# Weighted sums of a cross-attention kernel: both halves of a group in one PSUM bank, two banks in turn

**Trace summary.** The page is one execution under the profiler, slowest core; times in us unless marked ns, Lnnn a source line. Parts: engine busy times, 40 slices in busy tenths (PEclk is TensorE's granted clock), DMA queues, the critical chain, the costliest instruction groups (busy, mean ns, idle before and its releaser), DMA issues.

```text
span 1430.6 us, 44411 instructions
## 1 busy us (share of the span) xinstructions
PE 1276.2 (89%) x17040; PEld 962.6 (67%) x17040; DVE 979.8 (68%) x2468; ACT 653.7 (46%) x1652; POOL 762.2 (53%) x637
## 2 busy tenths in 40 slices
PE   7689979999998999899899989988997899999991
PEld 6467748776865877676687767766766566666660
DVE  5367846877588688667868875887783456666661
ACT  4245523544344355334434533443441357777670
POOL 3454534654455655355566535565335237787773
PEclk8989989999999999999999999999999879999995
DMA  7373641111101111010121101012000639999984
GB/s 215 96 212 99 157 76 36 33 31 29 29 22 41 49 41 37 12 40 25 35 58 33 34 18 42 23 31 63 28 2 23 192 81 223 227 220 221 208 187 90
DMA packets 124786, 118.70 MB, mean 83 GB/s; under 512 B 37566, under 2 KB 114594, under 8 KB 124594
## 3 DMA queue, kind: packets, MB, share of 16 engines
q1 hardware_dynamic: 108017, 98.54, 25.5%
q0 software_dynamic: 15696, 16.74, 7.0%
q10 hardware_dynamic: 880, 0.82, 0.2%
HBM read 83.35 MB, written 32.66 MB: 81 GB/s over the span
## 4 chain that ended last, share of the span: by engine, by line
PE 32%; DVE 26%; DMA 13%; issue 12%; SPq 7%; POOL 5%; ACT 4%; DVEq 1%; POOLq 0%; ACTq 0%
PE ps L1237 19%; PE ps L1335 11%; DMA moe_sum<-eo,xe 7%; DVE ps L1018 6%; DVE pt L1077 3%; ACT probs L779 3%; DVE neg_max L1033 2%; POOL pt_lo L617 2%; DMA wd<-in_ed_t 2%; DVE ps L1060 2%; DVE ut_lo L1069 2%; DVE row_inv L1049 2%; POOL moe_sum L702 2%; DMA raw<-in_ctx_rows 2%; SPq L460 1%
## 5 line engine op out<-in xcount | busy, mean ns | idle before, releaser
L617 POOL TENSOR_TENSOR pt_lo<-pt,pt_hi 128x1536 bf16<-128x1536 f32 (+1 forms) x104 | 311.5, 2995 | 342.0 <-ACT pt_hi L759 339.3
L1237 PE MATMUL ps<-pt_hi,c_hi 128*128 128x256 f16 (+1 forms) x1152 | 324.3, 282 | 45.9 <-DVE ut_lo L1069 45.9
L1237 PE MATMUL ps<-pt_lo,c_hi 128*128 128x256 bf16 (+1 forms) x1152 | 323.7, 281 | 0.0
L1237 PE MATMUL ps<-pt_hi,c_lo 128*128 128x256 f16 (+1 forms) x1152 | 323.6, 281 | 0.0
L779 ACT ACTIVATE probs<-ps,neg_max 128x361 f32<-128x361 f32 x400 | 219.5, 562 | 218.6 <-DVE neg_max L1033 218.6
L1335 PE MATMUL ps<-ct_hi,q_hi 128*32 128x361 f16 x3200 | 264.8, 320 | 23.4 <-ACT probs L779 19.5
L1077 DVE STREAM_TRANSPOSE pt<-probs 128x1536 f32<-128x1536 f32 (+1 forms) x104 | 176.8, 1700 | 140.7 <-POOL pt_lo L617 88.5
L1335 PE MATMUL ps<-ct_lo,q_hi 128*32 128x361 bf16 x3200 | 263.9, 319 | 0.0
L1335 PE MATMUL ps<-ct_hi,q_lo 128*32 128x361 f16 x3200 | 263.7, 319 | 0.0
L759 ACT ACTIVATE pt_hi<-pt 128x1536 f16<-128x1536 f32 (+1 forms) x104 | 148.7, 1430 | 197.3 <-DVE pt L1077 197.3
L702 POOL DMA_INDIRECT moe_sum<-eo,xe x128 | 194.3, 1518 | 79.7 <-issue 32.9
(11 more groups left out here) (173 smaller groups left out, 2521.8 us busy)
## 6 DMA issues: line engine op xcount, KB each, us to landing
wgu<-in_egu_t SPq DMA_DIRECT2D x64, 352.0 KB
xn_rows<-row SPq DMA_DIRECT2D x15, 802.5 KB
raw<-in_ctx_rows SPq DMA_DIRECT2D x376, 32.0 KB, 1.8
raw<-in_ctx_cols SPq DMA_DIRECT2D x64, 180.5 KB, 2.3
xe<-xn_rows SPq DMA_DIRECT2D x64, 150.6 KB
wd<-in_ed_t SPq DMA_DIRECT2D x64, 88.0 KB
wd<-in_ed_t SPq DMA_DIRECT2D x64, 64.0 KB
n_hi<-in_wv_t SPq DMA_DIRECT2D x2, 1024.0 KB, 6.0
```

The costliest lines, as they stand in the source:

```text
L617: nc.gpsimd.tensor_tensor(pt_lo[g % 2][:, :, off:off + m], pt[:, :, 0:m], pt_hi[g % 2][:, :, off:off + m], ALU.subtract).then_inc(s_plo, 1)
L1237: ins = nc.tensor.matmul(dst, l, r, start=first and n == 0, stop=last and n == len(steps) - 1)
```

**Old kernel.**

| | before |
|---|---|
| median of 3 runs (lowest, highest) | 1431.86 us (1422.81, 1433.36) |
| the profiled execution's own time | 1432.0 us |
| its span in the profile | 1430.6 us |
| granted TensorE clock, mean | 0.957 of full speed |
| TensorE matmul busy | 1276.2 us (89%) |
| VectorE busy | 979.8 us (68%) |
| GpSimd busy | 762.2 us (53%) |
| ScalarE busy | 653.7 us (46%) |

**Reference program.**

```python
# x: (8, 100, 256), ctx: (8, 1444, 256), 16 heads of 128
q = (inputs_q @ Wq).reshape(b, sq, H, HD) * (1.0 / np.sqrt(HD))
k = (inputs_kv @ Wk).reshape(b, skv, H, HD)
v = (inputs_kv @ Wv).reshape(b, skv, H, HD)
scores = jnp.einsum('bqhd,bkhd->bhqk', q, k)
attn = jax.nn.softmax(scores, axis=-1)
ctx = jnp.einsum('bhqk,bkhd->bqhd', attn, v).reshape(b, sq, H * HD)
return ctx @ Wo
...
x = x + jnp.tanh(g_xattn[0]) * attention(layernorm(x), ctx_2048, Wq, Wk, Wv, Wo)
x = x + jnp.tanh(g_ffn[0]) * ffn(layernorm(x), ...)   # 64 experts, top 6, and a shared one
```

**Change tried.** The two halves of 128 context columns were held in two banks of PSUM (`acc[:, 0]` and `acc[:, 1]`), by every group. Now both halves of a group of 256 columns lie side by side in one bank, groups with an even number in one bank and with an odd number in the other; the last group of a batch element (320 columns) still takes both banks. TensorE waits, ahead of groups 1 to 4, for the low half of the group two back instead of the one just before; groups 0 and 5 wait for the low half of the group just before. The scaling, the high half and the low half are one operation each instead of two, so their semaphores count groups and not halves. In VectorE's program the low half of the sums stood between the maxima of the first and of the second half of a step's scores; it now stands behind all of the step's maxima.

```diff
+        def sums_of(g):
+
+            if g < NG - 1:
+                return ps[:, 5 + g % 2, 0:DC * group_width(g)].rearrange("p (c q) -> p c q", c=DC)
+            return acc[:, :, 0:group_width(g)]
...
 # ScalarE
-                            for c in range(DC):
-                                sc.wait_ge(s_uscale, (i + at) * 2 * NG * DC + (j * NG + g) * DC + c + 1)
-                                nc.scalar.activation(ut_hi[:, c, g * 256:g * 256 + w], acc[:, c, 0:w], ACT.Copy).then_inc(s_uhi, 1)
+                            sc.wait_ge(s_uscale, (i + at) * 2 * NG + j * NG + g + 1)
+                            nc.scalar.activation(ut_hi[:, :, g * 256:g * 256 + w], sums_of(g), ACT.Copy).then_inc(s_uhi, 1)
...
 # VectorE, scaled
-                for c in range(DC):
-                    dve.wait_ge(s_accfull, n * DC + c + 1)
-                    nc.vector.tensor_tensor(acc[:, c, 0:w], acc[:, c, 0:w], inv_t[:].rearrange("p k q -> p (k q)")[:, 0:w],
-                                            ALU.mult).then_inc(s_uscale, 1)
+                dve.wait_ge(s_accfull, n + 1)
+                nc.vector.tensor_tensor(sums_of(g), sums_of(g),
+                                        inv_t[:].rearrange("p k q -> p (k q)")[:, 0:w].unsqueeze(1).to_broadcast([128, DC, w]),
+                                        ALU.mult).then_inc(s_uscale, 1)
...
 # VectorE, weighted_low
-                for c in range(DC):
-                    dve.wait_ge(s_uhi, n * DC + c + 1)
-                    cols = slice(g * 256, g * 256 + w)
-                    nc.vector.tensor_tensor(ut_lo[:, c, cols], acc[:, c, 0:w], ut_hi[:, c, cols], ALU.subtract).then_inc(s_accfree, 1)
+                dve.wait_ge(s_uhi, n + 1)
+                cols = slice(g * 256, g * 256 + w)
+                nc.vector.tensor_tensor(ut_lo[:, :, cols], sums_of(g), ut_hi[:, :, cols], ALU.subtract).then_inc(s_accfree, 1)
...
 # VectorE, pair
-                        largest_half(i, s, 0)
+                        for h in range(tile_subs(s) // 2):
+                            largest_half(i, s, h)
+                        largest(i, s)
                     for at, a in events_at(s, first):
                         if a in UT_LOW:
                             weighted_low(i + at, *UT_LOW[a])
-                    if s < STEPS:
-                        if tile_subs(s) > 2:
-                            largest_half(i, s, 1)
-                        largest(i, s)
...
 # TensorE, weighted_sum
-                        pe.wait_ge(s_accfree, i * 2 * NG * DC + (j * NG + g) * DC + 1)
+                        n = i * 2 * NG + j * NG + g
+
+                        if 0 < g < NG - 1:
+                            n -= 1
+                        pe.wait_ge(s_accfree, n + 1)
...
-                            ins = products(acc[:, d, 0:w], [(c_hi[:, j, c, cols], c_lo[:, j, c, cols],
+                            ins = products(sums_of(g)[:, d], [(c_hi[:, j, c, cols], c_lo[:, j, c, cols],
                                                              pt_hi[g % 2][:, c, 0:w], pt_lo[g % 2][:, c, 0:w])],
-                                           first=c == 0, last=c == KC - 1)
-                            if c == KC - 1:
+                                           first=c == 0 and (d == 0 or g == NG - 1), last=c == KC - 1 and (d == DC - 1 or g == NG - 1))
+                            if c == KC - 1 and d == DC - 1:
                                 ins.then_inc(s_accfull, 1)
```

More of the change, by code:

```diff
@@ L590, in split @@
                 if guard and k == CT_PIECES:
-                    pool.wait_ge(s_accfull, (n - 1) * NG * DC)
+                    pool.wait_ge(s_accfull, (n - 1) * NG)
                     pool.sem_inc(s_seen, 1)
@@ L757, in probs_high @@
                 if off == 0 and not (isinstance(i, int) and i == 0 and j * NG + g < 2):
-                    sc.wait_ge(s_accfull, i * 2 * NG * DC + (j * NG + g - 1) * DC)
+                    sc.wait_ge(s_accfull, i * 2 * NG + j * NG + g - 1)
                 nc.scalar.activation(pt_hi[g % 2][:, :, off:off + m], pt[:, :, 0:m], ACT.Copy).then_inc(s_phi, 1)
@@ L1391, in pair @@
                             j = Y_STEP[a]
-                            pe.wait_ge(s_accfree, (i + at) * 2 * NG * DC + (j + 1) * NG * DC + 1)
+                            pe.wait_ge(s_accfree, (i + at) * 2 * NG + (j + 1) * NG + 1)
                             pe.wait_ge(s_yfree, 2 * (i + at) + j + 1)
```

**Forecast.** The prediction took TensorE and VectorE by turns to bound the attention. It counted 22 us gained in 32 freed groups and 10 us given back in 16 others, 12 us less in sum: 1420 us, range 1400 to 1437 us.

**Effect.** Change in run time: +3.2%.

The changed kernel is slower: 1477.34 us median of 4 runs (1461.80 to 1479.54) against 1432.61 us for the kernel before (median of 4), a ratio of 1.032 with a 95% interval of 1.027 to 1.038. The profiled execution took 1477.4 us, with a span of 1476.0 us against 1430.6, and a mean granted TensorE clock of 0.943 against 0.957.

A forecast was written before the change was run, and what follows sets the result against it.

The forecast's parts named there:

- the price in the groups that keep the wait: Groups 0 and 5 of each batch element: TensorE's longer wait for the low half costs about 0.6 us in 16 groups, 10 us.
- The prediction's sentence on the other side: No TensorE slack in groups 0 and 5: 2 us lost in each of 16, no gain elsewhere, about 1450 us; chance 0.12.
- The gain from the freed groups: 32 groups where TensorE's wait for the preceding group's low half goes: about 0.7 us each, 22 us.
- a gap of 0.2 us: In VectorE's chain where VectorE is the limit: only this gap of some 0.2 us goes.
- Its ceiling of some 40 us: The most that removing TensorE's low-half wait in 32 groups could save, out of 47.5 us in 31 waits.
- the wait for the exponentials: Where VectorE is the limit, TensorE comes to wait for the exponentials instead, where it waited 19.5 us before.
- the 9.8 us that the prediction looked at: VectorE's step from the scaling at 653.18 to the reductions at 663.00, said to run without a gap.
- taken as neutral: In VectorE, one operation of twice the width should take about what the pair took.

**Why the prediction was wrong.**

**The outcome and its main cause.** The kernel became 3.2% slower, 1477.34 against 1432.61 us. The main cause is the place of the low half behind all of a step's maxima. With it put back between the two halves of the maxima, and the banks and single operations of the change kept, the kernel took 1434.4 us, 0.4% over the kernel before by the ratio of their runs. With the late place alone, in the banks of before, it took 1536.2 us, 7.9% over it. The low half is what frees the accumulator for the next group, and 15 of the 48 groups still wait for it: group 5 needs both banks, and group 0 needs the bank that group 5 held. With one more wait of the last projection these waits sum to 57.1 us, against 28.4 us with the low half back in its place. With it early for these groups alone the kernel took 1444.8 us, 1.3% over the kernel before.

**The step that failed: the price in the groups that keep the wait.** The prediction named this wait and said that it grows, but counted 0.6 us for each of 16 groups, 10 us in all. Measured, the periods of groups 5 and 0, from one group's scaling to the next, grew by 36 us, 2.4 us for each of 15. Ahead of group 5 the low half ends 2.1 us later, by the full length of the second reduction and the small maxima operations (in one such step TensorE's first matmul came 4.42 us behind the scaling instead of 2.32). Part of that was hidden, as TensorE was hardly in the chain there before; the eight groups 5 lost 1.4 us each. Ahead of group 0 the low half ends 3.1 us later in six of the seven, as the second reduction must wait there for TensorE's last scores. TensorE's matmuls were already 91% of the chain in such a stretch, so nothing was hidden; the seven groups 0 lost 3.5 us each. TensorE cannot do the next scores in the meantime, as its program order puts the sums ahead of them. The trace of the kernel before held the warning: TensorE already waited for the low half ahead of 14 of these 15 groups, 23.1 us in all. The prediction's sentence on the other side had this mechanism at 2 us in each of 16 groups, with a chance of 0.12. It also added it up too low: 32 us on 1432 is 1464 us, and not about 1450.

**The gain from the freed groups: none.** Forecast were 0.7 us for each of 32 groups, 22 us. No row stood behind the 0.7: the prediction itself said that the low half's 0.74 us is only moved and that a gap of 0.2 us goes. Its ceiling of some 40 us was too high as well, as only 22.8 us of the 47.5 us of waiting lay in these groups. The waits did vanish, but the periods of groups 1 to 3 went from 439 to 438 us, and those of group 4 grew. TensorE's idle time went over to the wait for the exponentials (19.5 to 39.3 us, and 44.5 us with the low half put back), which the prediction saw as a possibility for a part and which was nearly the whole. Nor is it one engine that sets the pace there. VectorE ran without a gap in the 9.8 us that the prediction looked at, but in a like stretch of the changed kernel it idled 3.76 us for GpSimd's low part of the probabilities and 2.35 us for the exponentials: the chain goes round through several engines, and an earlier bank for TensorE's sums shortens no part of it.

**What the prediction left out: the clock.** Idle time was counted once, as idle. But behind many of the longer stretches TensorE ran at half clock, for 82 us of the attention instead of 34. A stretch of 2.40 us ahead of the sums and one of 1.52 us ahead of the scores became 1.65 and 4.04 us, both ahead of scores, and the scores after the 4.04 us took 6.74 us instead of 3.86. Three periods with such a stretch grew by 2.7 to 3.2 us each, in all 9 of the 12 us that group 4 lost. With 1.73 us of useless transposes in one of these stretches the clock stayed full there, and the period fell from 26.4 to 23.5 us, where the kernel before had 23.4. In the kernel's time no gain is shown: it took 1471.7 us, 3.4% over the kernel before of its own session. The late low half shares in the clock's cost too: with it early for all groups, group 4's periods sum to 203 us, with it late for groups 0 to 3 to 211.

**The single operations** were taken as neutral. In VectorE they are: 0.67 us for one against 0.73 for the pair. Alone they took 1440.7 us, 1.2% over the kernel before. A part of that is the last group, where the stages of the two column halves no longer overlap and the clock was lower (14.9 against 12.7 us). About half of it, in the profiled execution, lies in the experts behind the attention, which the edit does not touch; whether that is chance is not shown.

**What stays open** is how the 36 us of the groups 5 and 0 split between the wait itself and the half clock behind it. TensorE's waits ahead of them grew by 31 us (23.1 to 54.5), but a part of that was hidden in group 5. Filling 1.9 us of each of group 5's idle stretches lowered half-clock time from 82 to 55 us, but its runs spread from 1463 to 1479 us and their ratio to the kernel before was 1.036.

**What to carry to other kernels.**

The operation that frees a buffer can sit on the critical path of every user that still has only one buffer. Before such an operation is moved back, list the users that the double buffering does not reach, here 15 of 48, look whether they wait already, and price each at the whole length of what is put in front, less only what the chain there shows as slack. Before a removed wait is counted as gain, sum the waits of the freed users alone, and look at what the chain runs through in that stretch; if it is other engines, the idle time will only move. Where TensorE's idle time moves, look at the longest single stretch as well as at the sum, because two short ones can become a long one with half clock behind it.

**What the runs showed of the hardware.**

After idle stretches of 4.03 to 4.05 us on TensorE its scores ran at half clock in all three places where they occurred in the changed kernel. Shorter stretches went either way. Those of 3.32 us (ending at 358.3 and 630.8 us) and of 2.92 us (740.1 us) left the clock full, while 3.00 us (218.5 us) and 3.10 us (467.7 us) were followed by half clock; 2.18 us ending at 491.3 us left it full, and the same 2.18 us ending at 762.1 us did not. So the length of the last idle stretch alone does not tell whether the clock falls. The runs of one kernel differ by up to 1.2% along with their mean clock: the 1461.8 us run of the changed kernel had 0.960, and the others 0.943 to 0.947.
